# A weight ring of two 1 MB slots in place of four 512 KB slots, and layer-norm inputs copied piece by piece

## The edit

The ring's eight blocks become two slots of four blocks instead of four slots of two. A load now takes four blocks, and the load for two slots on is queued at the last tile of a slot rather than at the first. After the output projection, the bf16 copy and the square of x are made for each chunk of channels right after that chunk's add, instead of all at once when the eight adds are done.

```diff
-               "slot_consumers": [{} for _ in range(4)], "dma_ev": {}}
-        PREFETCH = 2
+               "slot_consumers": [{} for _ in range(2)], "dma_ev": {}}
...
-        def ws_issue_pair(bp_):
-            while conv["wb_ev"][2 * bp_] is None or \
-                    conv["wb_ev"][2 * bp_ + 1] is None:
+        def ws_issue_pair(qd):
+            while any(conv["wb_ev"][4 * qd + j] is None for j in range(4)):
                 pump(6)
-            slot = wst["issued"] % 4
+            slot = wst["issued"] % 2
...
-                             wring[:, 2 * slot:2 * slot + 2, :],
-                             wc_h[2 * bp_:2 * bp_ + 2].transpose([1, 0, 2])),
+                             wring[:, 4 * slot:4 * slot + 4, :],
+                             wc_h[4 * qd:4 * qd + 4].transpose([1, 0, 2])),
...
-            if ti == 0:
-                nb = bp_ + PREFETCH
-                if nb * 16 < wst["end"]:
+            if ti == 31:
+                nb = qd + 2
+                if nb * 32 < wst["end"]:
                     ws_issue_pair(nb)
...
+        def ln_stats_src(tau, c, deps):
+            t0 = tau * ts
+            e_xb = bld.op("act", lambda q, c=c, t0=t0: q.activation(
+                bp(XB0, c), xres[:, c, t0:t0 + ts], AF.Copy),
+                deps=deps + R_bp["xb"].wr_deps())
+            R_xres[tau].did_read(e_xb)
+            R_bp["xb"].did_write(e_xb)
+            e_xsq = bld.op("act", lambda q, c=c, t0=t0: q.activation(
+                dsq[:, c, :], xres[:, c, t0:t0 + ts], AF.Square),
+                deps=deps + R_dsq.wr_deps())
+            R_xres[tau].did_read(e_xsq)
+            R_dsq.did_write(e_xsq)
+
+        def ln_front(tau, dep_extra=(), pre=False):
...
+            if pre:
+                e_xb = ("e", "act", bld.cnt["act"])
+                e_xsq = e_xb
+            else:
...
                 Rx.did_write(e_add)
-            ctx2 = ln_front(tau)
+                ln_stats_src(tau, cc, [e_add])
+            ctx2 = ln_front(tau, pre=True)
```

More of the change, by code:

```diff
@@ L346, in ws_issue_pair @@
             wst["slot_consumers"][slot] = {}
-            deps.append(conv["wb_ev"][2 * bp_])
-            deps.append(conv["wb_ev"][2 * bp_ + 1])
-            ev = bld.dma("wr%d" % slot, "sp", lambda q, bp_=bp_, slot=slot:
+            for j in range(4):
+                deps.append(conv["wb_ev"][4 * qd + j])
+            ev = bld.dma("wr%d" % slot, "sp", lambda q, qd=qd, slot=slot:
                          q.dma_start(
-                             wring[:, 2 * slot:2 * slot + 2, :],
-                             wc_h[2 * bp_:2 * bp_ + 2].transpose([1, 0, 2])),
+                             wring[:, 4 * slot:4 * slot + 4, :],
+                             wc_h[4 * qd:4 * qd + 4].transpose([1, 0, 2])),
                          deps=deps)
-            wst["dma_ev"][bp_] = (ev, slot)
+            wst["dma_ev"][qd] = (ev, slot)
         def ws_start(tile_base, ntiles):
@@ L358, in ws_start @@
             wst["end"] = tile_base + ntiles
-            p0 = tile_base // 16
-            for k in range(PREFETCH):
-                if (p0 + k) * 16 < wst["end"]:
+            p0 = tile_base // 32
+            for k in range(2):
+                if (p0 + k) * 32 < wst["end"]:
                     ws_issue_pair(p0 + k)
@@ L366, in ws_tile @@
             wst["pos"] += 1
-            bp_, ti = t // 16, t % 16
-            ev, slot = wst["dma_ev"][bp_]
+            qd, ti = t // 32, t % 32
+            ev, slot = wst["dma_ev"][qd]
             _merge(wst["slot_consumers"][slot], consumer_ev)
-            if ti == 0:
-                nb = bp_ + PREFETCH
-                if nb * 16 < wst["end"]:
+            if ti == 31:
+                nb = qd + 2
+                if nb * 32 < wst["end"]:
                     ws_issue_pair(nb)
-            ap = wring[:, 2 * slot + ti // 8, (ti % 8) * 128:
+            ap = wring[:, 4 * slot + ti // 8, (ti % 8) * 128:
                        (ti % 8) * 128 + 128]
@@ L393, in proj_group @@
             return ev
-        def ln_front(tau, dep_extra=()):
+        def ln_stats_src(tau, c, deps):
[11 more added lines that the diff above has]
+        def ln_front(tau, dep_extra=(), pre=False):
             t0 = tau * ts
@@ L399, in ln_front @@
             deps0 = Rx.rd_deps() + list(dep_extra)
[L400 to L407, removed]
+            if pre:
+                e_xb = ("e", "act", bld.cnt["act"])
+                e_xsq = e_xb
+            else:
+                e_xb = bld.op("act", lambda q: q.activation(
+                    bp3(XB0), xt, AF.Copy), deps=deps0 + R_bp["xb"].wr_deps())
+                Rx.did_read(e_xb)
+                R_bp["xb"].did_write(e_xb)
+                e_xsq = bld.op("act", lambda q: q.activation(
+                    dsq[:], xt, AF.Square), deps=deps0 + R_dsq.wr_deps())
+                Rx.did_read(e_xsq)
+                R_dsq.did_write(e_xsq)
             b0, d0 = banks.acquire(pin=True)
@@ L419, in ln_front @@
             e_s0 = bld.op("pe", lambda q, b0=b0: mm_stats(q, b0, False),
-                          deps=d0 + [e_xb, ev_ones])
+                          deps=d0 + [e_xb, ev_ones] + R_bp["xb"].rd_deps())
             banks.wrote(b0, e_s0)
@@ L423, in ln_front @@
             e_s1 = bld.op("pe", lambda q, b1=b1: mm_stats(q, b1, True),
-                          deps=d1 + [e_xsq])
+                          deps=d1 + [e_xsq] + R_dsq.rd_deps())
             banks.wrote(b1, e_s1)
```

## The program it belongs to

```python
x = layernorm(x, ln0_w, ln0_b)
for l in range(L):                                   # L = 4, C = 1024, F = 4096
    h = layernorm(x, ln1_w[l], ln1_b[l]); hh = time_shift(h)
    xk, xv, xr = (h * m[l] + hh * (1 - m[l]) for m in (tmk, tmv, tmr))
    k, v = xk @ Wk[l].T, xv @ Wv[l].T
    sr = sigmoid(xr @ Wr[l].T)
    x = x + (sr * wkv(time_decay[l], time_first[l], k, v)) @ Wo[l].T
    h = layernorm(x, ln2_w[l], ln2_b[l]); hh = time_shift(h)
    xk, xr = (h * m[l] + hh * (1 - m[l]) for m in (cmk, cmr))
    kf = square(relu(xk @ Wck[l].T))                 # 4096 wide
    x = x + sigmoid(xr @ Wcr[l].T) * (kf @ Wcv[l].T)
```

## Baseline

| what | value |
|---|---|
| time, median of 2 runs (lowest to highest) | 6307.46 us (6302.23 to 6312.69) |
| the profiled execution's own time | 6312.34 us |
| its span on the slowest core | 6310.8 us |
| TensorE matmul busy | 3996.5 us, 63% of the span |
| VectorE / ScalarE / GpSimd busy | 43% / 33% / 16% |
| weight-ring loads | 1100 of 512 KB, median 4.5 us from issue to landing |
| granted TensorE clock on this core, mean | 0.799 of full speed |

### Profiler output for the unedited kernel

The page is one execution under the profiler, slowest core; times in us unless marked ns, Lnnn a source line. Parts: engine busy times, 40 slices in busy tenths (PEclk is TensorE's granted clock), DMA queues, the critical chain, the costliest instruction groups (busy, mean ns, idle before and its releaser), DMA issues.

```text
span 6310.8 us, 62678 instructions; the slowest of 8 cores (6287.2 to 6310.8 us)
## 1 busy us (share of the span) xinstructions
PE 3996.5 (63%) x18700; PEld 1908.5 (30%) x18700; DVE 2727.2 (43%) x3884; ACT 2054.7 (33%) x3003; POOL 1025.1 (16%) x1332
## 2 busy tenths in 40 slices
PE   2246447667494675849567594775947759477455
PEld 0022223323242332324233242332423324233222
DVE  3453154443534434354353534435344353442544
ACT  3333033423334242333424243342433424333121
POOL 2332232222223223232332000000000000000000
PEclk6567669788796887879788797887978879788777
DMA  5355557666575666657565241332414324133233
GB/s 175 119 156 178 179 164 227 185 201 209 171 238 161 213 195 193 210 169 243 165 208 189 85 147 58 129 100 87 148 58 129 99 88 145 59 130 125 84 127 102
DMA packets 410469, 954.61 MB, mean 151 GB/s; under 512 B 31936, under 2 KB 42384, under 8 KB 410144
## 3 DMA queue, kind: packets, MB, share of 16 engines
q1 hardware_dynamic: 299344, 576.98, 29.2%
q0 software_dynamic: 100400, 355.26, 17.4%
q10 hardware_dynamic: 10400, 18.35, 0.9%
HBM read 825.95 MB, written 124.52 MB: 151 GB/s over the span
## 4 chain that ended last, share of the span: by engine, by line
PE 51%; DVE 19%; DMA 12%; ACT 10%; issue 5%; POOL 3%; DVEq 0%; ACTq 0%; SPq 0%; POOLq 0%
PE bank L387 45%; DMA wstage<-wsrc 8%; DMA wring<-wcache 4%; PE bank L416 4%; DVE sdf L636 3%; DVE bpool L558 3%; DVE snf L626 3%; ACT bpool L400 2%; POOL wconv L326 2%; DVE snf L486 2%; ACT h L525 2%; DVE snf L481 1%; ACT sdf L667 1%; ACT srf L681 1%; DVE sdf L661 1%
## 5 line engine op out<-in xcount | busy, mean ns | idle before, releaser
L387 PE MATMUL bank<-bpool,wring 128*128 128x448 bf16 x12480 | 2513.2, 364 | 837.8 <-DVE bpool L558 653.9
L387 PEld LDWEIGHTS bank<-bpool,wring 128*128 128x128 bf16 x12480 | 1242.7, 100 | 2129.3 <-issue 1070.2
L326 POOL CAST wconv<-wstage 128x1024 bf16<-128x1024 f32 x440 | 547.0, 1243 | 2161.9 <-DMA wstage<-wsrc 2161.9
L387 PE MATMUL bank<-rwkv,wring 128*128 128x448 bf16 x1280 | 292.1, 397 | 803.5 <-DVE rwkv L691 803.5
L558 DVE SCALAR_TENSOR_TENSOR bpool<-dsq,cvb,h 128x448 bf16<-128x448 bf16 x880 | 632.3, 723 | 89.0 <-DVE dsq L547 3.1
L932 POOL DMA_DIRECT2D out<-xres x5 | 4.3, 853 | 2855.7 <-issue 2500.5
L790 DVE TENSOR_TENSOR sdf<-rwkv,bank 128x448 f32<-128x448 bf16 x160 | 99.4, 621 | 850.7 <-PE bank L387 850.7
L416 PE MATMUL bank<-bpool,ones 128*1 128x448 bf16 x440 | 172.2, 571 | 423.1 <-ACT bpool L400 423.1
L387 PEld LDWEIGHTS bank<-rwkv,wring 128*128 128x128 bf16 x1280 | 136.8, 108 | 958.8 <-issue 868.6
L534 DVE COPY bcol<-h 128x8 bf16<-128x8 bf16 x45 | 11.6, 258 | 920.6 <-ACT h L525 920.1
L580 ACT ACT_TABLE_LOAD x19 | 24.4, 1283 | 1130.0 <-PE bank L387 1130.0
(11 more groups left out here) (79 smaller groups left out, 4078.7 us busy)
## 6 DMA issues: line engine op xcount, KB each, us to landing
wring<-wcache SPq DMA_DIRECT2D x1100, 512.0 KB, 4.5
wstage<-wsrc POOLq DMA_DIRECT2D x440, 512.0 KB, 4.6
wcache<-wconv POOLq DMA_DIRECT2D x440, 256.0 KB, 2.4
xres<-x ACTq DMA_DIRECT2D x5, 1792.0 KB, 26.3
snf<-x ACTq DMA_DIRECT2D x5, 1792.0 KB, 12.8
out<-xres POOLq DMA_DIRECT2D x5, 1792.0 KB, 6.9
cvs<-cvec SPq DMA_DIRECT2D x1, 192.0 KB, 2.7
```

The costliest lines, as they stand in the source:

```text
L326: ev_cvt = bld.op("gps", lambda q, s=s: q.tensor_copy(wconv[:, s, :], wstage[:, s, :]), deps=cdeps)
L387: last = q.matmul(banks.t[bank][:, 0:ts], ap, moving_fn(j), start=(j == 0), stop=(j == nacc - 1))
```

## Expected

Limits: TensorE in long projection runs, a serial hand-off at the layer norm after the output projection. 6307 + 220 (weight stalls) - 50 (layer norm) is about 6470; 6460 us was predicted, 8 in 10 between 6290 and 6720.

## Timing with the edit

New time over old: 1.0246, so slower.

The change made the kernel slower: 6453.23 us is the shortest timed execution after it, 6302.23 us the shortest before. The ratio is 1.0246, with a 95% interval of 1.0192 to 1.03, so the loss is clear, but whether it is over or under 2% is not settled.

The account below looks back on a forecast made before the run.

Parts of the forecast that it names:

- the ring: Weight loads in two 1 MB slots: about 1 us of stall for each early load too late, some 220 us lost.
- The landing times: Weight ring: a 1 MB load takes about 5.2 us late, 6.8 us or more while weights are being converted.
- Late loads: Weight loads after conversion: 5.7 us with hand-offs just fits 6.24 us; a few should stall and cancel the layer-norm gain.
- The number of waits: Weight ring during conversion: some 22 of 26 loads in a pass stall, over about ten passes until 3600 us.
- The layer norm: After the output projection: pieces of 2.05 us beside the matmuls, 0.5 us saved per site, 10 us over 20 sites.
- That 50: Layer norm after the output projection: the most it could save, taken off in the sum for the forecast time.
- The other side that was named: Weight ring: one large transfer alone on its queue lands within 6.2 us early as well, stalls vanish, 6290 us.

## Looking back

### Why the prediction was right, and where two of its terms were wrong

**The main cause.** The slower time comes from the ring: the two 1 MB slots alone cost 129.5 us of the 144.8 us (core spans of 6414.9 and 6430.2 against 6285.4 us). A load into a slot can start only when the slot's last matmul is done, and must land while the other slot's 32 matmuls run, 6.2 us: that is its lead. While weights are being converted it takes 7.1 us (median over nine passes of that time), so TensorE waits: 120 times for 143.9 us in those nine passes, against 42 times for 49.5 us before. Both sides of this were tested. With a third 1 MB slot, so with two slots of lead and the layer norm as before, loads took 7.5 us and TensorE waited for none of them: 6229.5 us. With the whole change but no conversion after the first layer, loads took 5.3 us and TensorE waited 6.1 us in nine passes: 6237.0 us. It is neither the size of a transfer nor the shorter lead alone, but a lead shorter than the landing.

**The landing times were right.** The prediction worked out 5.2 us for a late 1 MB load, from 512 KB landing in 3.6 us and 1.64 us of packets, and 6.8 us or more for an early one. Measured: 5.3 and 6.9 us in the same stretches. Late loads, after the conversion, fit: eight passes there wait 4.3 us for weights altogether, against 3.2 before. From 3.6 and 5.3 us, 512 KB more cost 1.7 us, and 1.9 us of a load would not depend on its size, an estimate from a straight line through these two. The Trainium skill, DMA: Bandwidth & Descriptors, section "Anatomy of one DMA — SWDGE (gpsimd) path", gives about 2.0 us as the fixed part of a transfer issued from GpSimd; the estimate agrees with it for these loads, which are issued from the sync engine.

**The number of waits was wrong, by more than half.** The prediction took 1 us for each of some 22 of 26 loads in a pass, over ten passes: 220 us. Measured: 13.3 waits in a pass (120 over nine) of 1.2 us each, where 4.7 were there before (42 over nine): 94.4 us more in nine passes. The price of a wait and the count of loads at risk were near: the first five slots of a pass were never waited for, which leaves 21. Two things were left out. First, a wait helps the next load: it was issued as the wait began, and so has the wait and 6.2 us to land in. From the seventh slot of a pass on, a slot was waited for in 17 of 60 cases where the slot before it had cost a wait of 1 us or more, and in 97 of 120 where it had not. Second, the eight loads of Wcv (the wide projection at the end of channel mixing) in a pass could hardly get worse. Before, a group of Wcv is 32 matmuls on two 512 KB loads; it waits for both at its start and frees both slots at its end, so even the four small slots gave it one group, 6.2 us, of lead. Counted by place in the pass, 39 of the 42 waits in the nine passes before stood at Wcv, and 49 of the 120 after.

**The layer norm was wrong in sign.** The prediction had 0.5 us saved at each of 20 sites; the layer-norm part alone cost 23.5 us, 1.2 us a site. The mechanism was right: a later add waits for the copy and square of the piece before, since all pieces of a time tile are one region, and the step is 2.00 us against 2.05 predicted. The terms that failed are two, shown at one of the 20 sites. The first add was put 1.84 us after the first matmul, the mean of a group; it came at 3.26 us, and had come at 3.25 in the kernel before. TensorE had waited 39 us, its granted clock was 0.50 over these 3.3 us, the 1.2 GHz level, and its first matmuls were 0.37 us apart. With eight steps of 2.00 us and 0.35 us to TensorE that makes 19.6 us, against 19.46 measured and 19.08 before. And the statistics themselves were taken as unchanged: they took 4.93 us before, behind 4.4 us of idle time of TensorE, and 5.74 us after, behind 5.1 us. The second sum took 1.69 us at a granted clock of 1.00 before, and 2.80 at 0.58 after. That the longer idle time brought the lower clock is not shown. At this site 0.38 us of a later start and 0.81 us of slower sums make 1.2 us; over all 20 sites the means are 0.75 us (18.97 to 19.72) and 0.41 us (5.20 to 5.61), which again make 1.2 us. Of the later start, 0.46 us is the last square, for which the first sums wait too in the new code; whether they gain by waiting for the last copy alone was not run.

**The sum came out by luck of two errors.** The ring cost some 90 us less than was forecast (129.5 against 220), and the layer norm cost 23.5 us where the sum took off 50. That 50 was itself at odds with the prediction, which expected 10 and had it cancelled by late loads; 6307 + 220 - 50 is 6477, and 6460 was stated. With 1.0246 the time is about 6463 us (6307.46 x 1.0246). The other side that was named, that one large load lands within 6.2 us beside the conversion as well, did not happen: it took 6.9 us.

**Larger loads were not what the kernel lacked.** The Trainium skill, DMA: Bandwidth & Descriptors, section "Bandwidth", says to batch DMAs to 1 MiB or more for at least 75% of the peak, as measured there for transfers issued from GpSimd. The trace agrees that larger loads move bytes better, 1 MB in 5.3 us against 512 KB in 3.6; no run here shows the 75%. But the ring's bytes per pass are the same, and its rate was not what TensorE waited for: after the conversion a pass of 263 us took 52 loads of 512 KB with 0.4 us of waits. In a ring of fixed size the larger loads gained a rate that was not needed and lost lead that was.

### What to carry to other kernels

In a ring, compare two numbers from the profile before changing the size of a load: the landing time in the busiest stretch, and the compute time between the moment a slot comes free and the moment its next content is wanted. Fewer, larger slots in the same memory shorten the second and lengthen the first; if memory can be found, try one more slot: here a third of 1 MB was worth 185.4 us (a fifth slot of 512 KB was not tried). When work is cut into pieces so that it can overlap, look whether the pieces still share one dependence region: here they did, and the overlap became a chain of add, copy and square.

### What the runs showed that was not expected

- The kernel before was short of lead itself, in Wcv. With three slots of 1 MB, in memory taken from the conversion's second staging and cast buffers and a row of the layer norm, it became faster than the kernel before by 55.9 us (6229.5 against 6285.4), and its nine passes took 2394 us against 2462. The conversion didn't need its second buffers to keep these passes fed: TensorE waited for no weights in them.
